# One float32 matmul for the value product of an FFN, in place of three float32r matmuls of split operands

**Trace summary.** The page is one execution under the profiler, slowest core; times in us unless marked ns, Lnnn a source line. Parts: engine busy times, 40 slices in busy tenths (PEclk is TensorE's granted clock), DMA queues, the critical chain, the costliest instruction groups (busy, mean ns, idle before and its releaser), DMA issues. The chain is left out here.

```text
span 4708.3 us, 62495 instructions
## 1 busy us (share of the span) xinstructions
PE 4042.5 (86%) x17664; PEld 2490.8 (53%) x17664; DVE 4483.4 (95%) x5729; ACT 2977.6 (63%) x4899; POOL 3513.1 (75%) x2188
## 2 busy tenths in 40 slices
PE   5788988988988888988888888988988888988966
PEld 3455555555555555555555555555555555555544
DVE  1899999999999999999999999999999999999995
ACT  3566766656766666766666666666766666766653
POOL 2777787777887787777777777777877777877773
PEclk8799999999999999999999999999999999999978
DMA  1011111111110111110111110111110111110110
GB/s 67 27 41 46 50 50 37 41 50 46 50 50 28 51 50 46 50 51 28 50 46 49 51 46 32 50 46 51 50 46 32 50 46 50 50 46 32 41 41 23
DMA packets 73416, 210.50 MB, mean 45 GB/s; under 512 B 6273, under 2 KB 6529, under 8 KB 72642
## 3 DMA queue, kind: packets, MB, share of 16 engines
q1 hardware_dynamic: 73026, 205.98, 12.5%
HBM read 171.35 MB, written 34.60 MB: 44 GB/s over the span
## 5 line engine op out<-in xcount | busy, mean ns | idle before, releaser
L468 POOL TENSOR_TENSOR dbx<-u,b_all 128x2048 f32<-128x2048 f32 x512 | 2333.4, 4557 | 1.4 <-issue 1.2
L505 ACT ACTIVATE dec<-dt,neg_a 128x512 f32<-128x512 f32 x2048 | 1417.0, 692 | 1407.8 <-DVE h L636 1362.7
L636 DVE TENSOR_TENSOR_SCAN h<-dec,state,dbx 128x512 f32<-128x512 f32 x1536 | 1951.2, 1270 | 25.3 <-POOL state L452 11.1
L737 PEld LDWEIGHTS h_tok<-eye,h 128*128 128x128 f32 x8192 | 1011.6, 144 | 1452.5 <-issue 1147.4
L737 PE MATMUL h_tok<-eye,h 128*128 128x128 f32 x8192 | 1292.9, 282 | 504.3 <-DVE h L636 416.2
L652 DVE SCALAR_TENSOR_TENSOR xs<-h_tok,bc_tok,xs 128x512 f32<-128x512 f32 x2048 | 1484.1, 725 | 27.1 <-PE h_tok L737 24.1
L787 PE MATMUL ring<-mixed,w_k 128*128 128x512 f32 x2048 | 1016.2, 611 | 41.3 <-DVE mixed L686 41.3
L787 PE MATMUL ring<-w_r,mixed 128*128 128x512 f32 x2048 | 996.3, 595 | 0.0
L636 DVE TENSOR_TENSOR_SCAN h<-dec,dbx 128x512 f32<-128x512 f32 x512 | 618.4, 1208 | 14.4 <-ACT dec L505 12.7
L426 POOL TENSOR_TENSOR xs<-xs,gated 128x512 f32<-128x512 f32 x256 | 327.3, 1284 | 331.6 <-DVE gated L700 328.4
L787 PEld LDWEIGHTS ring<-mixed,w_k 128*128 128x128 f32 x2048 | 354.0, 197 | 268.3 <-issue 251.5
(11 more groups left out here) (54 smaller groups left out, 3010.8 us busy)
## 6 DMA issues: line engine op xcount, KB each, us to landing
b_all<-scratch_b SPq DMA_DIRECT2D x256, 512.0 KB, 3.6
xs<-in_x SPq DMA_DIRECT2D x32, 1024.0 KB, 5.5
out_y<-xs SPq DMA_DIRECT2D x32, 1024.0 KB, 5.2
w_k<-in_wk_t SPq DMA_DIRECT2D x1, 1024.0 KB
w_r<-in_wr_t SPq DMA_DIRECT2D x1, 1024.0 KB
h<-in_wv_t SPq DMA_DIRECT2D x1, 1024.0 KB
scratch_b<-bc_t SPq DMA_DIRECT2D x64, 16.0 KB
w_x<-in_xp_t SPq DMA_DIRECT2D x1, 192.0 KB
```

The lines of the kernel that those rows point to most:

```text
L468: pool.tensor_tensor(dbx[:, n % 2], u[:], b_n, ALU.mult).then_inc(dbx_ready, 1)
L505: act.activation(dec[:, unit % 2], dt[:, j % 2, g], ACT.Exp, scale=neg_a[:, g, n:n + 1]).then_inc(dec_ready, 1)
L636: dve.tensor_tensor_scan(h[:, n % 2, g], dec[:, unit % 2], dbx[:, n % 2, g], 0.0 if j % PER_BATCH == 0 else state[:, n, g:g + 1], ALU.mult ...
L737: ins = pe.transpose(h_tok[:, unit % 2, g * P:(g + 1) * P], h[:, m % 2, g, t * P:(t + 1) * P], eye[:])
```

**Timings so far.**

- time before, median of 3 runs: 4707.6 us (4705.85 to 4708.17)
- profiled execution, its span: 4708.3 us
- TensorE matmul busy: 4042.5 us (86%), 17664 instructions
- TensorE weight load busy: 2490.8 us (53%)
- VectorE busy: 4483.4 us (95%), 5729 instructions
- ScalarE busy: 2977.6 us (63%), 4899 instructions
- GpSimd busy: 3513.1 us (75%), 2188 instructions
- mean granted TensorE clock: 0.964 of full speed

**Reference program.**

```python
def ffn(x, W_r, W_k, W_v, mu_r, mu_k):
    x_prev = jnp.concatenate([jnp.zeros((B, 1, C), x.dtype), x[:, :-1, :]], axis=1)
    xr = mu_r * x + (1.0 - mu_r) * x_prev
    xk = mu_k * x + (1.0 - mu_k) * x_prev
    r = sigmoid(xr @ W_r.T)
    k_act = square(relu(xk @ W_k.T))
    return r * (k_act @ W_v.T)          # the value product

def scan_layer(x, x_proj_w, x_proj_b, dt_proj_w, dt_proj_b, A_log):
    dt_r, Bm, C = split(x @ x_proj_w.T + x_proj_b, [64, 80], axis=-1)
    dt = softplus(dt_r @ dt_proj_w.T + dt_proj_b)
    # h[l] = exp(dt[l] * A) * h[l-1] + dt[l] * x[l] * Bm[l], for 16 states of each channel
    return einsum('bldn,bln->bld', h, C)

x = x + 0.5 * ffn(layernorm(x), ...)
x = x + scan_layer(layernorm(x), ...)
x = x + 0.5 * ffn(layernorm(x), ...)
```

**Change tried.** The squared key is written once, into `key`, and neither it nor the weight `w_v` is split. A value tile takes four float32 matmul steps instead of twelve float32r steps. The rounding copy of the key on ScalarE (K has two steps there instead of three), the subtraction on GpSimd and the waits that belonged to them are gone, and in the setup the rounding copy and the subtraction of the weight. The squared key no longer overwrites `relu`, so the D pieces need no wait for the split. In the timetable a V step now costs 1.0 as a K or R step does, where it cost 0.25, so that V takes 4.0 a tile instead of 3.0 and all phases of the plan shift somewhat.

```diff
--- before.py
+++ after.py
@@ -20,7 +20,6 @@
 from concourse import mybir
 
 F32 = mybir.dt.float32
-F32R = mybir.dt.float32r
 ALU = mybir.AluOpType
 ACT = mybir.ActivationFunctionType
 
@@ -62,9 +61,9 @@
          + some("K1", -1, 0, 1, 2))
 
 
-PE_COST = {"T": 0.8, "Z": 0.5, "C": 0.3, "V": 0.25}
-PE_STEPS = {"T": 1, "Z": 1, "K": DG, "R": DG, "V": 3 * DG, "P": DG, "C": 1, "D": 1}
-ACT_STEPS = {"T": 2, "Z": 1, "K": 3, "R": 1, "V": 0, "P": 2, "C": 1, "D": 2}
+PE_COST = {"T": 0.8, "Z": 0.5, "C": 0.3}
+PE_STEPS = {"T": 1, "Z": 1, "K": DG, "R": DG, "V": DG, "P": DG, "C": 1, "D": 1}
+ACT_STEPS = {"T": 2, "Z": 1, "K": 2, "R": 1, "V": 0, "P": 2, "C": 1, "D": 2}
 
 LATER = dict(T=0, Z=1, K=1, R=1, V=0, P=1, C=0, D=0, mix=1)
 LOGARITHMS = 4
@@ -115,7 +114,7 @@
             act[at % PHASES].insert(0, (at // PHASES, "L", 0, 0))
             give_pool(at, "dt", 0)
         if p[0] == "K":
-            split_at[p, k] = give_pool(at, "K" + p[1], k)
+            split_at[p, k] = at
     for p, k in in_turn:
         if p[0] == "T":
             for s in range(2):
@@ -207,8 +206,7 @@
         w_r = sb("w_r", [P, DG, D])
         w_k = sb("w_k", [P, DG, D])
 
-        w_v_high = sb("w_v_high", [P, DG, D])
-        w_v_low = sb("w_v_low", [P, DG, D])
+        w_v = sb("w_v", [P, DG, D])
         w_x = sb("w_x", [P, DG, PROJ])
         w_dt = sb("w_dt", [RANK + 1, D])
         b_x = sb("b_x", [PROJ, 1])
@@ -227,8 +225,7 @@
         mixed = sb("mixed", [P, 2, DG, T + 1])
         carry = sb("carry", [P, 2, 2, DG])
         relu = sb("relu", [P, DG, T])
-        key_high = sb("key_high", [P, DG, T])
-        key_low = sb("key_low", [P, DG, T])
+        key = sb("key", [P, DG, T])
         gate = sb("gate", [P, TT, D])
         gated = sb("gated", [P, 2, D])
         z_t = sb("z_t", [P, DG, T])
@@ -240,7 +237,6 @@
         b_all = sb("b_all", [P, 2, BG, T])
         dbx = sb("dbx", [P, 2, DG, T])
         h = sb("h", [P, 2, DG, T])
-        w_v_raw = h[:, 0]
         state = sb("state", [P, N, DG])
         stats = sb("stats", [P, 3, TT, 6])
         mean_var = sb("mean_var", [P, 3, TT, 2])
@@ -254,8 +250,6 @@
 
         weights_in = sem("weights_in")
         consts = sem("consts")
-        v_scaled = sem("v_scaled")
-        v_high = sem("v_high")
         a_exp = sem("a_exp")
         x_in = [sem(f"x_in{b}", 4) for b in range(RING)]
         stored = sem("stored", 16)
@@ -270,8 +264,6 @@
         turned = sem("turned", 2 * DG)
         carried = sem("carried", 4)
         squared = sem("squared", 2 * DG)
-        rounded = sem("rounded", 2 * DG)
-        key_split = sem("key_split", 2 * DG)
         x_added = sem("x_added", 2 * TT)
         exp_done = sem("exp_done", DG)
         log_done = sem("log_done", DG)
@@ -338,7 +330,7 @@
         @block.sync
         def _(sp):
             for dst, src in ((eye[:], ident), (mu[:, 0], mu_r), (mu[:, 1], mu_k), (b_x[:], xp_b),
-                             (neg_a[:], a_log), (w_k[:], wk_t), (w_r[:], wr_t), (w_v_raw, wv_t), (w_x[:], xp_t),
+                             (neg_a[:], a_log), (w_k[:], wk_t), (w_r[:], wr_t), (w_v[:], wv_t), (w_x[:], xp_t),
                              (w_dt[0:RANK, :], dt_t), (w_dt[RANK:RANK + 1, :], dt_b)):
                 sp.dma_start(dst, src).then_inc(weights_in, 16)
 
@@ -397,9 +389,7 @@
             pool.memset(mixed[:, :, :, T:T + 1], 0.0)
             pool.wait_ge(weights_in, WEIGHTS_LOADED)
             pool.tensor_scalar(one_mu[:], mu[:], -1.0, 1.0, ALU.mult, ALU.add)
-            pool.tensor_scalar(w_v_raw, w_v_raw, 0.25, None, ALU.mult).then_inc(v_scaled, 1)
-            pool.wait_ge(v_high, 1)
-            pool.tensor_tensor(w_v_low[:].bitcast(F32R), w_v_raw, w_v_high[:], ALU.subtract)
+            pool.tensor_scalar(w_v[:], w_v[:], 0.25, None, ALU.mult).then_inc(consts, 1)
             pool.wait_ge(a_exp, 1)
             pool.tensor_scalar(neg_a[:], neg_a[:], -1.0, None, ALU.mult).then_inc(consts, 1)
 
@@ -432,12 +422,6 @@
                     pool.wait_ge(log_done, count(it, log_done, DG * j + g + 1))
                     pool.tensor_tensor(dt[:, j % 2, g], dt[:, j % 2, g], relu[:, g], ALU.add).then_inc(
                         dt_ready, 1)
-
-            def split_key(it, j, which, k):
-
-                pool.wait_ge(rounded, count(it, rounded, DG * ffn_number(KIND[which], j) + k + 1))
-                pool.tensor_tensor(key_low[:, k].bitcast(F32R), relu[:, k], key_high[:, k], ALU.subtract).then_inc(
-                    key_split, 1)
 
             def driving_terms(it, j):
 
@@ -474,8 +458,6 @@
                     for what, k, _, j in it.due(pool_share[slot]):
                         if what[0] == "A":
                             add(it, j, what[1], k)
-                        if what[0] == "K":
-                            split_key(it, j, what[1], k)
                         if what[0] == "N":
                             scale_and_shift(it, j, KIND[what[1]])
                         if what == "dt":
@@ -490,9 +472,7 @@
         def _(act):
             act.wait_ge(weights_in, WEIGHTS_LOADED)
             act.activation(neg_a[:], neg_a[:], ACT.Exp).then_inc(a_exp, 1)
-            act.wait_ge(v_scaled, 1)
-            act.copy(w_v_high[:].bitcast(F32R), w_v_raw).then_inc(v_high, 1)
-            act.wait_ge(consts, 2)
+            act.wait_ge(consts, 3)
 
             def decay(it, j, unit):
 
@@ -535,10 +515,6 @@
 
                         if (at := count(it, dt_ready, DG * j)) is not None:
                             act.wait_ge(dt_ready, at)
-                    if what == "D" and k == 0:
-
-                        last = ffn_number(1, j - 2) if j >= 2 else ffn_number(0, j)
-                        act.wait_ge(key_split, count(it, key_split, DG * (last + 1)))
                     if what == "C":
 
                         if (at := count(it, summed, N * TT * (j - 1))) is not None:
@@ -554,13 +530,10 @@
                         ins.then_inc(turned, 1)
                 elif what == "K" and step == 0:
                     act.activation(relu[:, k], src, ACT.Relu).then_inc(free, 1)
-                elif what == "K" and step == 2:
-                    act.wait_ge(squared, count(it, squared, DG * ffn_number(KIND[piece[1]], j) + k + 1))
-                    act.copy(key_high[:, k].bitcast(F32R), relu[:, k]).then_inc(rounded, 1)
                 elif what == "K":
 
                     act.wait_ge(*read_through(it, j, piece, k))
-                    act.activation(relu[:, k], relu[:, k], ACT.Square).then_inc(squared, 1)
+                    act.activation(key[:, k], relu[:, k], ACT.Square).then_inc(squared, 1)
                 elif what == "R":
 
                     act.activation(gate[:, k], src, ACT.Tanh, scale=0.5).then_inc(free, 1)
@@ -621,7 +594,7 @@
         @block.vector
         def _(dve):
             dve.memset(dt_r[RANK:RANK + 1, :], 1.0).then_inc(consts, 1)
-            dve.wait_ge(consts, 2)
+            dve.wait_ge(consts, 3)
 
             def scan(it, j, n, g):
                 unit = n * DG + g
@@ -723,7 +696,7 @@
         @block.tensor
         def _(pe):
             pe.wait_ge(weights_in, WEIGHTS_LOADED)
-            pe.wait_ge(consts, 2)
+            pe.wait_ge(consts, 3)
 
             def turn_h(it, j, m, t):
 
@@ -740,16 +713,14 @@
 
             def operands(piece, k, step):
 
-                c, part = step % DG, step // DG
+                c = step
                 cols = slice(k * P, (k + 1) * P)
                 if piece[0] == "K":
                     return w_k[:, c, cols], mixed[:, 1, c, 0:T]
                 if piece[0] == "R":
                     return mixed[:, 0, c, cols], w_r[:, c]
                 if piece[0] == "V":
-
-                    return ((key_low if part == 1 else key_high)[:, c, cols].bitcast(F32R),
-                            (w_v_low if part == 2 else w_v_high)[:, c].bitcast(F32R))
+                    return key[:, c, cols], w_v[:, c]
                 return w_x[:, c], z_t[:, c]
 
             def fill_bank(it, j, piece, k, step):
@@ -766,7 +737,7 @@
 
                         pe.wait_ge(*read_through(it, j, "T" + piece[1], DG - 1))
                     if what == "V" and k == 0:
-                        pe.wait_ge(key_split, count(it, key_split, DG * (ffn_number(KIND[piece[1]], j) + 1)))
+                        pe.wait_ge(squared, count(it, squared, DG * (ffn_number(KIND[piece[1]], j) + 1)))
                     if what == "P":
 
                         pe.wait_ge(*read_through(it, j, "Z", DG - 1))
```

**Effect.** Change in run time: +3.3%.

The changed kernel takes 4863.05 us (median of 4 runs, 4855.99 to 4870.52) against 4707.77 us before: a ratio of 1.0329, 95% interval 1.0315 to 1.0342. It is slower by 155 us, where 17 us less had been forecast.

The account below looks back on a forecast made before the run. VectorE was taken to bound the middle; 4707.6 less 6.4 (setup), 4.3 (drain), 4.3 (first chunk) and 5 (fewer waits), plus 3 (lost clock), gave 4690.6 us. Predicted: 4691 us, range 4672 to 4722 us.

Parts of the forecast that it names:

- pace-setter: Middle of the kernel: VectorE sets the pace, busy 986.8 us from 2000 to 3000 us, against TensorE's 875.8.
- The step on the value tile: TensorE: a value tile goes from 2.82 us to 1.74 us, 1.08 us less, about 276 us over 256 tiles.
- nearly all hidden behind VectorE: Whole kernel: of about 276 us of TensorE time saved, nearly all would not shorten the run.
- The ends: Setup, drain and first chunk: savings on the path of 6.4 us, 4.3 us and about 4.3 us.
- The first chunk: Start of the kernel: gives about the same saving as the drain's four value tiles, 4.3 us.
- The middle: Between the ends: 13 us per 1000 idle; shorter GpSimd and TensorE queues may save 5 us of waits.
- a rider to the clock: Shifted timetable, named only along with the half-clock stretches as leading to 4740 us; no size of its own.
- The rival of the clock: TensorE, idle more often, falls to half clock in ten to fifteen stretches, about 4 us each: 4740 us; slower had chance 0.12.

**Why the prediction was wrong.**

**What cost the time.** The change made the kernel slower mainly through the timetable, not through the product. The cost of a value step was set to 1.0, so that a value tile fills 4.0 units of the plan instead of 3.0, and in 42 of the 64 phases of an iteration TensorE's other matmul steps changed. The kernel before with only this plan took 4852.0 us against 4706.4 us (ratio 1.0306); the changed kernel with the old plan took 4727.9 us (1.0047), out of 1.0329 for the change. Inside the plan the largest cause found is one inversion: ScalarE is given the reads of the C tile and of the first D tile ahead of the read of a gate tile whose PSUM bank TensorE needs for its third D product. In the changed kernel, the gate tile read one phase earlier and the first D tile one later gave back 87 of the 155 us (4776.4 us). In the kernel before, the opposite move (the gate tile one phase later, the first D tile one earlier) cost 113 us (4821.1 us).

**How it reaches VectorE.** The prediction rightly had VectorE as the pace-setter (987 of 1000 us busy in the middle). But that pace hangs on two in-order queues with almost no lead: ScalarE works one decay ahead, TensorE's transposes have two buffers. In the changed kernel ScalarE waited 1.43 us for a tile not yet made, TensorE 1.18 us for a bank that ScalarE had not read, and VectorE 0.72 us for a decay and 0.85 us for a transposed state, or 1.58 us where the clock was halved. In the mean that came to 3.2 us in five phases of each iteration.

**The step on the value tile: wrong sign.** The prediction took 13.89 us of the drain with x32 as 32 matmuls, 0.434 us each, and a tile as four of them, 1.74 us, a gain of 1.08 us. But x32 counts records, and the four tiles of four steps are 16 matmuls: 0.868 us each, two records apiece. The drain after the change shows it: four value tiles in 13.90 us, 3.47 us a tile, where twelve float32r steps took 2.82. It is a loss of 0.65 us a tile. The counts were there to be read: 2048 records for the key product, where 256 tiles of four steps make 1024. The Trainium skill (FP8 and Floating Point Precision, TensorE Precision Notes) says that true FP32 takes four passes through the array. By the trace the ratio of a float32 to a float32r step is 0.868 to 0.235, 3.7, which is near that; no run counts the passes.

**The step "nearly all hidden behind VectorE": right in the main, and measured.** With the old plan the 166 us more of TensorE time cost 22 us, or 29 without the 7 us that the setup gave back. Fifteen float32r steps a tile in the kernel before (three of them repeated), 0.71 us more a tile or 180 us in all, cost much the same: 4730.1 us, ratio 1.0056. With one float32r matmul a step in the changed kernel (the low parts left out) TensorE was busy for 411 us less, and it still took 4826.6 us. So the mis-sized tile alone turned a forecast gain into a small loss; it does not make the large one.

**The ends.** The setup gave 7.0 us back (VectorE starts at 20.57 instead of 27.53 us), 6.4 had been forecast; 0.5 of the 7.0 is an earlier start of the scaling of the weight (14.82 instead of 15.28 us). The last value tiles cost 4 x 0.65 = 2.6 us more instead of giving 4.3 back. The first chunk gave back nothing: VectorE's first scan starts at 133.45 instead of 136.59 us, so that 3.1 of the 7.0 us were left by then. How much of that is the value product was not separated.

**The middle: 5 us less waiting forecast, 109 us more idle time measured** (VectorE idle 152 of 4000 us against 43). This is the step that failed and carried the error: the sum held nothing for the shifted timetable, which was mentioned only as a rider to the clock and had no price of its own. By itself it costs 146 us, as the kernel before with the new plan shows.

**The rival of the clock came in part, and by another way.** It said that TensorE, idle more often for having less to do, would fall to half clock in ten to fifteen stretches. TensorE had more to do, and the mean granted clock of the middle went only from 0.98 to 0.97. But by the clock records the time at half clock (0.50, 1.2 GHz in place of 2.4) in those 4000 us rose from 140 to 253 us, and part of it falls where TensorE comes back from its 1.18 us wait. There four transposes take 1.06 us instead of 0.60, and VectorE waits for them. In the 9 of 27 iterations that keep full clock, the five phases take 11.5 us; in the 18 others 12.8 to 14.5. With the gate tile read first, and in the kernel before, none of the 27 has half clock there. From these means, an estimate: of the 3.2 us an iteration lost in the five phases, 1.1 go with the half clock, about 32 of the 155 us over 29 iterations; in the kernel before with the gate tile read later it is 2.2 of 3.7 us. So the half clock made the inversion dearer, but did not start the loss: at full clock the five phases still take 11.5 us instead of 9.4. Why it comes in some iterations and not in others stays open.

**What stays open.** Between the changed kernel with the gate tile read first (4776.4 us) and with the old plan (4727.9 us) lie 48 us. By the starts of the scans it is 0.9 us an iteration in the phases 3, 4 and 36, and 0.7 us in the phases 42 to 46 (10.1 against 9.4). The new plan has two matmuls in each of the phases 0 to 3, where the old one has one in phase 2. At full clock in the changed kernel two float32 matmuls and the four transposes take 2.15 us from start to start (958.41 to 960.56 us), against 1.82 us of VectorE in such a phase. That this is the cause was not tried. With ScalarE's reads of C and D one phase later the changed kernel took 4786.2 us: that mended the inversion and made a new wait, of TensorE for the mixed T tiles, 70.8 us instead of 19.9.

**What to carry to other kernels.**

Where a static timetable drives in-order engines, a change to its cost table is a change of its own: time it alone, apart from the arithmetic that it came with. Check too what else an edit of the table moves: here one read moved by a phase pushed another out of its place. Before that, look at which reader of a shared bank stands behind a read of something not yet made. When a duration is taken from a merged row, divide by the number of operations in the source, not by the number of records, and check the two against each other. And read the granted clock right behind a short wait, not only its mean over the kernel.

**What the runs showed of the hardware.**

- A float32 matmul of 128x128 by 128x512 is two MATMUL records of 0.434 us at full clock, 0.868 us together; a float32r one is one record, 0.235 us. Three float32r matmuls of split operands are thus cheaper for TensorE (0.70 us) than one float32 matmul.
- A short wait of TensorE grew on its way: with the gate tile read late in the kernel before, TensorE waited 33 us in 28 iterations for the bank, and the whole kernel took 113 us longer. In 23 of 27 iterations the granted clock was 0.50 for a stretch behind the wait; the five phases took 12.3 to 14.2 us there, 10.8 in the iterations at full clock, and 9.4 without the wait.
- In the changed kernel with one float32r matmul a step the granted clock was 0.91, with TensorE busy for 821 of 1000 us; in the kernel before it was 0.98, with 878. That kernel was still 36 us faster than the changed one at 0.97. Of its 27 us an iteration at half clock only 2.3 lay in the phases 43 to 45, so where the half clock falls counts, not the mean.
